# The causal mask added by VectorE in PSUM in place of four TensorE products per group

## Chip, cores and metric

The kernel runs on one core of a Trainium2 chip. The metric is device microseconds of one execution. Engines are called TensorE (PE in the rows, PEld for its weight loads), VectorE (DVE), ScalarE (ACT), GpSimd (POOL) and SyncE (SP).

## What is computed

The input is a batch of 8 sequences of 1024 tokens with 512 features. Each token is embedded, goes through one causal attention layer with 16 heads of 32 features and a residual, and then through a mixture of 32 experts (6 chosen per token, 192 slots each) with a shared expert and another residual. What the change touches is the attention score and its mask:

```
S = einsum('hid,hjd->hij', K, Q) * SCALE          # i: the row, taken from K; j: the summed index, from Q
delta = idx[:, None] - idx[None, :]
decay = where(delta < 0, 0.0, -delta)
S = where(delta < 0, -inf, S) + decay             # nothing is read from the future
C = softmax(S, axis=-1);  attn = C @ V
```

## The kernel before

The program has three parts: `embed`, `attend` and `experts`. The change lies in `attend`, which takes most of the span.

`attend` makes 32 passes: 8 batches, and in each batch 4 passes (`st.g` from 0 to 3, called the first to the fourth pass here), one for each set of 4 heads. A pass has 12 groups (`GROUPS`, index `m`). A group is one tile of 128 summed positions (`j`) against the rows of one half of the sequence (`half`) that are not wholly before it, 512, 384, 256 or 128 columns wide. Groups 0 to 3 are the first half, 4 to 11 the second. In eight of the twelve, 0 to 3 and 8 to 11, the tile lies on the diagonal, so that its first 128 columns need a mask; 4 to 7 need none.

Scores are kept with the summed index on the partitions. For a group, TensorE writes four banks of PSUM, one per head (`scores`): four products of depth 32 (line 1598), four of depth 5 which add the decay and the row's maximum (line 1602), and in a masked group four products of a 128x128 mask with an identity (lines 1605 to 1608). Each head's last product raises `scores_full`. ScalarE takes the exponential of each bank into SBUF (`soften`, line 1064), raising `exp_done`. TensorE then multiplies the exponentials of the group before with the values (`attend_group`, line 1621), and GpSimd adds them up over the groups for the softmax's sum (`add_probs`, line 979); for groups 3 and 11 VectorE does that (`add_narrow`, line 1225).

The row's maximum is made one pass ahead. After the scores of group m of a pass, TensorE makes four row products of the next pass (`row_scores`, line 1574) into banks of the same ring, and VectorE reduces each with the decay to a maximum (`row_maxima`, line 1234). Scores and row products take turns in a ring of six banks: the third row product of a group waits until the first two exponentials of that group are done (`exp_done`), and the third score product of the next group waits for the row maxima before it (`rows_done`). The first score product of a group waits for all four exponentials of the group before it.

Around these, at places written in tables (`PROJECT_AT`, `OUT_AT`, `QUARTER_AT`, `CHOOSE_AT` and others), TensorE makes other products into one further bank, in one of three gaps of a group: A is behind the scores, B behind `attend_group`, C behind the row products. They are the projections of later heads (lines 1558 and 1562) and, from the second batch on, work on the batch before: the output projection (line 1641, first pass only), the turning of rows, the router, the shared expert (lines 1665 and 1673) and the placing of tokens. VectorE has matching work in its own order: normalisation (lines 1264 to 1286), choice of experts (`choose`, lines 1306 to 1319, behind the row maxima of group 8), counting (lines 1324 and 1328, group 10), places (`find_places`, from line 1335, group 11), reciprocals (lines 1249 and 1395), the shared expert's gate (lines 1402 to 1406) and residual sums (lines 1254 and 1410). The first batch has none of this second kind of work.

Every engine runs its instructions in the order of the program. VectorE's order within group m, from `step`, is: the joined maxima if m is 0 or 4 (line 1243); gaps A and B; tail events placed before the row maxima; row maxima of m; `add_narrow`; reciprocals of sums; tail events placed behind; gap C.

Of the kernel before, what the change touches and what calls it, by code (L numbers as in the profile page):

```python
# [21 lines left out]
F32 = mybir.dt.float32  # L22
# [3 lines left out]
ALU = mybir.AluOpType  # L26
# [4 lines left out]
P = 128  # L31
# [6 lines left out]
HG = H // G  # L38
# [3 lines left out]
HALF = T // 2  # L42
# [8 lines left out]
NEG = -1e30  # L51
# [461 lines left out]
ITEMS = HG * N_GROUPS  # L513
RING = 6
N_PROBS = 2
N_UNUSED = HG - 1
NARROW = (3, 11)
WIDE = tuple(m for m in range(N_GROUPS) if m not in NARROW and GROUPS[m][1] > 0)
SOFT_LEAST = 2.0 ** -62
# [126 lines left out]
def attend(nc, io, dram, common):  # L646
    with ExitStack() as ctx:
# [3 lines left out]
        def ps(name):  # L651
            return ctx.enter_context(nc.psum_tensor("a_" + name, [P, 512], F32))

        def sem(name):
            return ctx.enter_context(nc.semaphore("a_" + name))
# [50 lines left out]

        ps_ring = [ps(f"ps_ring{k}") for k in range(RING)]
        ps_heads = ps("ps_heads")
# [42 lines left out]
        def late_part(half):  # L751
# [18 lines left out]

        consts_in, consts_made = sem("consts_in"), sem("consts_made")
        normed_half_in, normed_in = common.normed_half_in, common.normed_in
# [6 lines left out]
        rows_full, rows_done, max_done = sem("rows_full"), sem("rows_done"), sem("max_done")  # L779
        scores_full, exp_done, attended, added, narrow_added = (  # L780
            sem(n) for n in ("scores_full", "exp_done", "attended", "added", "narrow_added"))
        heads_taken, sums_inverted, heads_done = sem("heads_taken"), sem("sums_inverted"), sem("heads_done")
# [57 lines left out]
        def score_bank(m, h):  # L840
            return ps_ring[(2 * HG * m + h) % RING]

        def row_bank(k, h):
# [188 lines left out]
        def _(act):  # L1032
# [14 lines left out]
            def soften(st, m, h):  # L1047

                width = shape(m)[3]
                if h == 0 and GROUPS[m][1] > 0:  # L1050
# [5 lines left out]
                    if k >= 0 or not st.first:  # L1056
# [4 lines left out]
                        else:  # L1061
                            act.wait_ge(narrow_added, len(NARROW) * s + NARROW.index(of) + 1)
                act.wait_ge(scores_full, ITEMS * st.s + HG * m + h + 1)
                nc.scalar.activation(probs_of(m)[:, h, 0:width], score_bank(m, h)[:, 0:width], ACT.Exp).then_inc(exp_done, 1)  # L1064
# [141 lines left out]
        def _(dve):  # L1206
            dve.wait_ge(consts_in, 16 * N_CONSTS)
            nc.vector.tensor_copy(ident_b[:], ident[:])
            nc.vector.tensor_copy(before_b[:], before_f)
            nc.vector.tensor_scalar(mask_b[:], before_f, NEG, None, ALU.mult)  # L1210
            nc.vector.tensor_copy(key_shift[:], key_shift_f)
            nc.vector.tensor_copy(max_cols[:], max_cols_f).then_inc(consts_made, 1)
            dve.wait_ge(consts_made, N_MADE)

            def add_narrow(st, m):
# [230 lines left out]
            def step(st):  # L1446
# [4 lines left out]
                for m in range(N_GROUPS):  # L1451
                    if m == 0:
                        maxima(st.s, 1)
                    if m == HALF_GROUPS and st.rows:
                        maxima(st.s + 1, 0)
                    take_dense(st, m, A, chain)
                    take_dense(st, m, B, chain)
# [91 lines left out]
        def _(pe):  # L1549
# [35 lines left out]
            def scores(st, m):  # L1585

                half, j, i0, width = shape(m)
                masked = j * P == i0
                wait_from_1(pe, exp_done, ITEMS * st.s + HG * m)
# [10 lines left out]
                for h in range(HG):  # L1600
                    dims = slice(h * HD, h * HD + SHIFT)
                    mm = nc.tensor.matmul(score_bank(m, h)[:, 0:width], key_shift[dims, j * P:(j + 1) * P],  # L1602
                                          row_shift[st.g % 2][dims, i0:i0 + width], start=False, stop=not masked)
                    if not masked:
                        mm.then_inc(scores_full, 1)
                if masked:
                    for h in range(HG):
                        nc.tensor.matmul(score_bank(m, h)[:, 0:P], mask_b[:], ident_b[:], start=False,  # L1608
                                         stop=True).then_inc(scores_full, 1)

# [450 lines left out]
```

## Time and profile before

| | |
|---|---|
| median of 3 runs | 3522.24 us (3519.59 to 3523.66) |
| span of the profiled execution | 3573.7 us |
| TensorE matmul busy | 3211.0 us, 90% |
| TensorE weight loads busy | 1661.6 us, 46% |
| VectorE busy | 2111.2 us, 59% |
| GpSimd busy | 1669.2 us, 47% |
| ScalarE busy | 1218.6 us, 34% |

The profiled execution has its own time: its span from first to last instruction is 3573.7 us, longer than the median of the unprofiled runs. Durations of single instructions are read in it. A busy share says how much of the span an engine had an instruction in flight; it does not say which engine the others waited for. The order of starts in the timeline does.

### The profile page before, as it was taken

How to read it: one execution, taken by the hardware profiler on the slowest of the kernel's cores; microseconds unless marked ns; L12 is line 12 of the kernel's file. 1: busy time of each engine (PE TensorE's matmuls, PEld its weight loads, DVE VectorE, ACT ScalarE, POOL GpSimd, SP SyncE). 2: the span in 40 equal slices, each digit the busy share in tenths (PEclk: the TensorE clock that was granted, in tenths of full speed). 3: DMA queues.
4: the chain of work that ended last, by engine and by line, in shares of the span. 5: the costliest groups of instructions: out<-in, count | busy, mean ns of one | idle time of the engine just before them, and what ended most of it. 6: DMA issues, size and time to landing. Idle time of an engine off the chain costs nothing. (4 is left out here: it accounts for less than half of the span.)

```text
span 3573.7 us, 61644 instructions
## 1 busy us (share of the span) xinstructions
PE 3211.0 (90%) x20366; PEld 1661.6 (46%) x20366; DVE 2111.2 (59%) x5862; ACT 1218.6 (34%) x2823; POOL 1669.2 (47%) x924
## 2 busy tenths in 40 slices
PE   4567999999999999999999999999999998787997
PEld 2333434444444444444444444444444444355775
DVE  6853344466646664666466646664666467655655
ACT  3661333333333332333233323333333233311111
POOL 5740345355435553555355535553555356543332
PEclk8878999999999999999999999999999998878999
DMA  5872300112121101010101010101010100206996
GB/s 178 307 267 63 108 31 1 45 48 79 52 75 34 37 14 57 16 37 13 55 19 37 13 55 19 37 13 55 19 37 13 54 19 13 77 1 184 258 256 146
DMA packets 123825, 253.64 MB, mean 71 GB/s; under 512 B 38844, under 2 KB 41532, under 8 KB 121072
## 3 DMA queue, kind: packets, MB, share of 16 engines
q1 hardware_dynamic: 79168, 200.36, 16.8%
q0 software_dynamic: 44048, 49.26, 5.4%
q8 instruction: 169, 2.77, 0.3%
q14 instruction: 152, 1.25, 0.1%
q10 hardware_dynamic: 288, 0.00, 0.0%
HBM read 144.61 MB, written 202.16 MB: 97 GB/s over the span
## 5 line engine op out<-in xcount | busy, mean ns | idle before, releaser
L979 POOL TENSOR_TENSOR a_first_probs<-a_first_probs,a_probs 128x2048 f32<-128x2048 f32 (+2 forms) x256 | 950.3, 3712 | 936.8 <-ACT a_probs L1064 845.1
L1234 DVE CUSTOM_DVE_ANT_0 a_unused<-a_ps_ring,a_work 128x512 bf16<-128x512 f32 (+3 forms) x1536 | 779.1, 555 | 818.1 <-PE a_ps_ring L1574 814.0
L1064 ACT ACTIVATE a_probs<-a_ps_ring 128x512 f32<-128x512 f32 (+3 forms) x1280 | 508.4, 473 | 373.5 <-PE a_ps_ring L1608 266.8
L1598 PE MATMUL a_ps_ring<-a_k_t,a_q_t 32*128 32x512 f32 (+3 forms) x3072 | 434.1, 535 | 87.3 <-DVE a_row_max L1234 64.3
L1574 PE MATMUL a_ps_ring<-a_q_t,a_k_t 32*128 32x512 f32 (+3 forms) x3072 | 389.1, 545 | 14.5 <-DVE a_row_max L1234 12.5
L990 POOL DMA_INDIRECT d_slots<-a_rows,a_place_i x349 | 347.1, 994 | 78.8 <-issue 70.7
L986 POOL TENSOR_TENSOR a_attn_t<-a_attn_t,a_sum_inv 128x512 f32<-128x512 f32 x64 | 81.9, 1280 | 483.6 <-DVE a_sum_inv L1249 483.5
L1598 PEld LDWEIGHTS a_ps_ring<-a_k_t,a_q_t 32*128 32x128 f32 x3072 | 153.8, 184 | 288.2 <-issue 128.3
L1574 PEld LDWEIGHTS a_ps_ring<-a_q_t,a_k_t 32*128 32x128 f32 x3072 | 144.0, 188 | 281.8 <-issue 255.4
L1621 PE MATMUL a_ps_heads<-a_probs,a_values 128*32 128x512 f32 (+3 forms) x2560 | 265.6, 488 | 0.0
L1562 PE MATMUL a_ps_dense<-a_work,a_q_w 128*128 128x512 f32 x512 | 242.0, 616 | 16.4 <-PEq L142 7.5
L1558 PEld LDWEIGHTS a_ps_dense<-a_v_w,a_work 128*128 128x128 f32 x2048 | 234.4, 192 | 37.1 <-issue 36.2
L1562 PE MATMUL a_ps_dense<-a_work,a_k_w 128*128 128x512 f32 x512 | 237.8, 607 | 12.0 <-ACT a_rows_t L1099 9.1
L1558 PE MATMUL a_ps_dense<-a_v_w,a_work 128*128 128x128 f32 x2048 | 246.5, 279 | 1.6 <-ACT a_k_t L1044 0.9
L1064 ACT ACTIVATE a_first_probs<-a_ps_ring 128x512 f32<-128x512 f32 x256 | 135.8, 606 | 322.5 <-PE a_ps_ring L1608 299.5
L1249 DVE RECIPROCAL a_sum_inv<-a_sum_inv 128x128 f32<-128x128 f32 x256 | 229.7, 928 | 1.8 <-ACT a_sum_inv L1083 1.8
L1641 PE MATMUL a_ps_dense<-a_o_w,a_attn_t 128*128 128x512 f32 x448 | 209.7, 611 | 5.2 <-issue 4.0
L1973 POOL DMA_INDIRECT out<-x_y,x_index x64 | 90.5, 1414 | 232.4 <-DMA out<-x_y,x_index 115.7
L1673 PE MATMUL a_ps_dense<-a_sd,a_inner_t 128*128 128x512 f32 x224 | 151.6, 813 | 47.5 <-DVE a_gate_up L1335 42.4
L1602 PE MATMUL a_ps_ring<-a_row_shift,a_key_shift 5*128 5x512 bf16 (+3 forms) x1536 | 166.1, 328 | 0.0
L1562 PEld LDWEIGHTS a_ps_dense<-a_work,a_q_w 128*128 128x128 f32 x512 | 94.1, 194 | 145.4 <-issue 116.4
L1562 PEld LDWEIGHTS a_ps_dense<-a_work,a_k_w 128*128 128x128 f32 x512 | 92.4, 190 | 135.3 <-issue 116.5
(284 smaller groups left out, 4364.4 us busy)
## 6 DMA issues: line engine op xcount, KB each, us to landing
d_hidden<-e_hidden SPq DMA_DIRECT2D x7, 2048.0 KB, 8.2
d_normed_t<-e_normed_t SPq DMA_DIRECT2D x7, 2048.0 KB, 12.2
a_work<-d_normed_t SPq DMA_DIRECT2D x7, 2048.0 KB
a_hidden<-d_hidden SPq DMA_DIRECT2D x56, 256.0 KB, 2.8
out<-a_hidden SPq DMA_DIRECT2D x56, 256.0 KB
d_slots<-a_rows SPq DMA_DIRECT2D x32, 408.8 KB, 5.9
x_rows<-d_slots SPq DMA_DIRECT2D x32, 408.8 KB
x_w_gate<-w_gate SPq DMA_DIRECT2D x16, 512.0 KB
```

The costliest lines, as they stand in the source:

```text
L979: nc.gpsimd.tensor_tensor(total_of, total_of, probs_of(m)[:, :, 0:width], ALU.add).then_inc(added, 1)
L990: nc.gpsimd.indirect_dma_start(slot_rows, bass.IndirectOffsetOnAxis(ap=place_i[:, j, choice:choice + 1], axis=0), rows[:, j, :], None, bou ...
L1064: nc.scalar.activation(probs_of(m)[:, h, 0:width], score_bank(m, h)[:, 0:width], ACT.Exp).then_inc(exp_done, 1)
L1234: nc.vector.tensor_tensor_reduce(unused[:, (HG * k + h) % N_UNUSED, 0:width], row_bank(k, h)[:, 0:width], decay[:, at:at + width], 1.0, NE ...
L1249: nc.vector.reciprocal(sum_inv[half][:, cols], sum_inv[half][:, cols]).then_inc(sums_inverted, 1)
L1558: mm = nc.tensor.matmul(use.bank[:, t * P:(t + 1) * P], normed_t[:, c, tile * P:(tile + 1) * P], w[:, c, g * P:(g + 1) * P], start=(c == 0 ...
L1562: mm = nc.tensor.matmul(use.bank[:], w[:, c, g * P:(g + 1) * P], normed_t[:, c, half_cols(half)], start=(c == 0), stop=(c == DC - 1))
L1574: nc.tensor.matmul(row_bank(k, h)[:, 0:width], k_t[g][dims, i * P:(i + 1) * P], q_t[g][dims, j0:j0 + width], start=True, stop=True).then_i ...
L1598: nc.tensor.matmul(score_bank(m, h)[:, 0:width], q_t[st.g][dims, j * P:(j + 1) * P], k_t[st.g][dims, i0:i0 + width], start=True, stop=False)
L1602: mm = nc.tensor.matmul(score_bank(m, h)[:, 0:width], key_shift[dims, j * P:(j + 1) * P], row_shift[st.g % 2][dims, i0:i0 + width], start= ...
L1621: mm = nc.tensor.matmul(ps_heads[dims, at], values[g][:, j, dims], probs_of(m)[:, h, 0:width], start=(j == 0), stop=(j == last_j))
L1641: mm = nc.tensor.matmul(use.bank[:], attn_t[:, g, i * P:(i + 1) * P], o_w[:, g, :], start=(g == 0), stop=(g == G - 1))
```

## The change

VectorE adds the mask. For each masked group it makes two operations, each over two neighbouring PSUM banks (two heads), 128 columns of each, in place: scores plus a 128x128 mask in SBUF, repeated for the two banks. They stand in VectorE's order just ahead of gap A of the group, so behind everything of the group before. ScalarE's exponential of a masked group waits for `masked` instead of `scores_full`. TensorE's four mask products are left out; the depth-5 products now raise `scores_full` in every group. The mask itself is turned (it was a weight before, it is an addend now) and made once by two operations. The six ring banks are allocated as three pairs; their order is the same.

```
+MASKED = tuple(m for m in range(N_GROUPS) if GROUPS[m][0] * HALF <= GROUPS[m][1] * P)
...
-        ps_ring = [ps(f"ps_ring{k}") for k in range(RING)]
+        ps_pairs = [ctx.enter_context(nc.psum_tensor(f"a_ps_ring{k}", [P, 2, 512], F32)) for k in range(RING // 2)]
+        ps_ring = [ps_pairs[k // 2][:, k % 2, :] for k in range(RING)]
...
+        def score_pair(m, pair):
+            return ps_pairs[(2 * HG * m + 2 * pair) % RING // 2]
...
-                act.wait_ge(scores_full, ITEMS * st.s + HG * m + h + 1)
+                if m in MASKED:
+                    act.wait_ge(masked, HG // 2 * (len(MASKED) * st.s + MASKED.index(m)) + h // 2 + 1)
+                else:
+                    act.wait_ge(scores_full, ITEMS * st.s + HG * m + h + 1)
...
-            nc.vector.tensor_scalar(mask_b[:], before_f, NEG, None, ALU.mult)
+            nc.vector.tensor_tensor(mask_b[:], before_f, ident[:], ALU.add).then_inc(mask_step, 1)
+            dve.wait_ge(mask_step, 1)
+            nc.vector.tensor_scalar(mask_b[:], mask_b[:], -NEG, NEG, ALU.mult, ALU.add)
...
+            def mask_scores(st, m):
+
+                for pair in range(HG // 2):
+                    dve.wait_ge(scores_full, ITEMS * st.s + HG * m + 2 * pair + 2)
+                    diagonal = score_pair(m, pair)[:, :, 0:P]
+                    nc.vector.tensor_tensor(diagonal, diagonal, mask_b[:].unsqueeze(1).broadcast_to((P, 2, P)),
+                                            ALU.add).then_inc(masked, 1)
...
+                    if m in MASKED:
+                        mask_scores(st, m)
                     take_dense(st, m, A, chain)
...
-                masked = j * P == i0
...
-                                          row_shift[st.g % 2][dims, i0:i0 + width], start=False, stop=not masked)
-                    if not masked:
-                        mm.then_inc(scores_full, 1)
-                if masked:
-                    for h in range(HG):
-                        nc.tensor.matmul(score_bank(m, h)[:, 0:P], mask_b[:], ident_b[:], start=False,
-                                         stop=True).then_inc(scores_full, 1)
+                                          row_shift[st.g % 2][dims, i0:i0 + width], start=False, stop=True)
+                    mm.then_inc(scores_full, 1)
```

## Rows read from the trace of the kernel before

**Rows 1.** The page, part 1: busy microseconds, share of the span, instructions.

```profile
PE 3211.0 (90%) x20366; PEld 1661.6 (46%) x20366; DVE 2111.2 (59%) x5862; ACT 1218.6 (34%) x2823; POOL 1669.2 (47%) x924
```

**Rows 2.** Lines by form, TensorE: busy, mean ns of one, idle before.

```profile
L1608 PE MATMUL a_ps_ring<-a_ident_b,a_mask_b 128*128 128x128 bf16 x1024 | 104.7, 226 | 0.0
```

**Rows 3.** Timeline, second pass, groups 8 and 9: start, length, engine.

```profile
1509.43 0.40 PE L1608 MATMUL a_ps_ring<-a_ident_b,a_mask_b 128*128 128x128 bf16 x4
...
1509.70 2.06 ACT L1064 ACTIVATE a_probs<-a_ps_ring 128x512 f32<-128x512 f32 x4 [0.85 <-PE a_ps_ring L1608]
...
1509.71 0.49 DVE L1406 TENSOR_SCALAR a_inner_t<-a_inner_t 128x256 f32<-128x256 f32 x1
...
1509.76 1.06 PE L1621 MATMUL a_ps_heads<-a_probs,a_values 128*32 128x512 f32 x8
...
1510.76 0.57 PE L1574 MATMUL a_ps_ring<-a_q_t,a_k_t 32*128 32x128 f32 x8
...
1511.93 4.51 POOL L979 TENSOR_TENSOR a_first_probs<-a_first_probs,a_probs 128x2048 f32<-128x2048 f32 x1 [1.84 <-ACT a_probs L1064]
...
1514.79 1.74 DVE L1308 TENSOR_TENSOR a_soft_w<-a_soft_w,a_soft 128x64 f32<-128x64 f32 x1
...
1516.20 1.64 ACT L1064 ACTIVATE a_probs<-a_ps_ring 128x384 f32<-128x384 f32 x4
...
1517.26 0.71 PE L1574 MATMUL a_ps_ring<-a_q_t,a_k_t 32*128 32x256 f32 x8
...
1517.94 0.18 DVE L1319 FIND_INDEX8 a_late_top_at<-a_top,a_soft 128x8 uint32<-128x32 f32 x1
```

**Rows 4.** Lines by form, VectorE.

```profile
L1254 DVE TENSOR_TENSOR a_work<-a_ps_dense,a_work 128x512 f32<-128x512 f32 x28 | 19.4, 692 | 79.7 <-PE a_ps_dense L1641 79.7
...
L1335 DVE TENSOR_TENSOR a_gate_up<-a_is_top,a_ps_dense 128x384 f32<-128x384 bf16 x28 | 15.4, 551 | 22.1 <-PE a_ps_dense L1687 12.5 <-remote 9.6
```

**Rows 5.** Timeline, second pass, groups 10 and 11.

```profile
1521.67 0.71 PE L1598 MATMUL a_ps_ring<-a_k_t,a_q_t 32*128 32x256 f32 x8
...
1522.31 2.02 DVE L1324 TENSOR_TENSOR a_is_top<-a_experts_row,a_late_top_at 128x384 bf16<-128x384 f32 x1
...
1526.18 0.38 PE L1598 MATMUL a_ps_ring<-a_k_t,a_q_t 32*128 32x128 f32 x2 [1.50 <-DVE a_row_max L1234]
...
1529.54 0.56 DVE L1335 TENSOR_TENSOR a_gate_up<-a_is_top,a_ps_dense 128x384 f32<-128x384 bf16 x1 [1.34 <-remote]
...
1530.23 3.42 PE L1673 MATMUL a_ps_dense<-a_sd,a_inner_t 128*128 128x512 f32 x4 [2.41 <-DVE a_gate_up L1335]
```

**Rows 6.** Timeline, second pass, groups 1 and 2.

```profile
1464.18 0.17 DVE L1272 TENSOR_SCALAR a_variance<-a_moments 128x2 f32<-128x2 f32 x1
...
1464.71 0.71 PE L1574 MATMUL a_ps_ring<-a_q_t,a_k_t 32*128 32x256 f32 x8
...
1465.52 3.42 POOL L979 TENSOR_TENSOR a_first_probs<-a_first_probs,a_probs 128x1536 f32<-128x1536 f32 x1 [17.18 <-ACT a_probs L1064]
...
1468.65 0.31 DVE L1277 TENSOR_TENSOR a_square<-a_rstd 128x2 f32<-128x2 f32 x1
...
1469.60 1.27 DVE L1286 TENSOR_SCALAR a_rows<-a_hidden,a_moments,a_rstd 128x512 f32<-128x512 f32 x2
...
1471.08 0.93 PE L1574 MATMUL a_ps_ring<-a_q_t,a_k_t 32*128 32x384 f32 x8
```

**Rows 7.** Timeline, third pass, groups 0 and 1.

```profile
1538.55 0.22 DVE L1243 TENSOR_TENSOR a_max_cols<-a_row_max 128x16 bf16<-128x16 f32 x1
...
1539.26 0.49 PE L1574 MATMUL a_ps_ring<-a_q_t,a_k_t 32*128 32x128 f32 x4 [0.23 <-ACT a_first_probs L1064]
...
1543.53 0.71 PE L1574 MATMUL a_ps_ring<-a_q_t,a_k_t 32*128 32x256 f32 x8
...
1543.55 1.29 DVE L1264 BATCH_NORM_STATS2 a_stats<-a_hidden 128x6 f32<-128x512 f32 x2 [2.99 <-issue]
```

**Rows 8.** Timeline, first pass, group 8.

```profile
1423.78 0.29 DVE L1406 TENSOR_SCALAR a_inner_t<-a_inner_t 128x256 f32<-128x256 f32 x1
...
1426.82 0.50 PE L1574 MATMUL a_ps_ring<-a_q_t,a_k_t 32*128 32x128 f32 x8
```

**Rows 9.** Stretches: engines busy, then granted clock and DMA.

```profile
1531.00:1532.00 1.00, 1.00 (x2) 0.34 (x1) 0.93 (x9) 0.00 (x0) 0.00 (x0) 0.50 0.06 16
```

More of the change, by code:

```diff
@@ L769, in attend @@
         late_parts = [late_part(half) for half in range(2)]
-        consts_in, consts_made = sem("consts_in"), sem("consts_made")
+        consts_in, consts_made, mask_step = sem("consts_in"), sem("consts_made"), sem("mask_step")
         normed_half_in, normed_in = common.normed_half_in, common.normed_in
@@ L779, in attend @@
         rows_full, rows_done, max_done = sem("rows_full"), sem("rows_done"), sem("max_done")
-        scores_full, exp_done, attended, added, narrow_added = (
-            sem(n) for n in ("scores_full", "exp_done", "attended", "added", "narrow_added"))
+        scores_full, masked, exp_done, attended, added, narrow_added = (
+            sem(n) for n in ("scores_full", "masked", "exp_done", "attended", "added", "narrow_added"))
         heads_taken, sums_inverted, heads_done = sem("heads_taken"), sem("sums_inverted"), sem("heads_done")
```

## Prediction, made before the changed kernel was run

> **What bounds the kernel now.** I read the page's part 1 first, then the instructions grouped by line, then the timeline of single groups. Part 1 shows TensorE busy for 90% of the span and VectorE for 59% [rows 1], which looks like a spare engine taking work from a full one. The four mask products are small: 104.7 us of busy time for 1024 of them [rows 2], and as they overlap their neighbours, the next product starts 0.33 us after the first of the four (1509.43 to 1509.76, [rows 3]). With 8 masked groups in each of 32 passes that is 256 x 0.33 = 84 us of TensorE's time.
>
> The averages hide the order. TensorE's third row product of a group waits for the group's first two exponentials, and VectorE's work of the group before stands ahead of the new operations. So two times decide in each masked group: when VectorE is through with the group before, and when TensorE wants the second exponential. The reader is to compare them in the timeline. TensorE already stands still for VectorE in places: 1.50 us ahead of the scores of group 11 and 2.41 us ahead of a product behind it [rows 5].
>
> **One new operation.** VectorE adds 128x256 from PSUM with one operand in SBUF. The same kind took 692 ns for 512 elements and 551 for 384, with a bf16 operand [rows 4]; the same slope gives 0.41 for 256. I take 0.42 for one and 0.77 for the pair, an estimate: neighbours overlap a little. No row writes PSUM from VectorE. As bounds stand 0.22, an operation of 128x16 (1538.55, [rows 7]), and 0.69, one of twice the size [rows 4]. I stay at 0.42, as shape and source are those of the nearest rows. That the mask is made by two operations instead of one happens once and is left out.
>
> Two waits are new. VectorE waits for the scores with its gap work and the row maxima of the same group queued behind, and TensorE's next scores wait for those maxima. ScalarE waits for the mask with the other exponentials and the evacuations of the gaps queued behind.
>
> There is one way in which it could be far dearer. Line 1308, a tensor_tensor of 64 elements with both operands in SBUF, took 1.74 us and ended at 1516.53, just after GpSimd's addition (1511.93 plus 4.51 is 1516.44) [rows 3]: it was held. The Trainium skill (SBUF — State Buffer, "Who interferes with whom") says that a VectorE instruction with two SBUF inputs contends with a GpSimd instruction that reads SBUF, and one with at most one SBUF input does not. The trace agrees on the first half; by the second the mask operations are not held, and otherwise one could last up to the addition's 4.5 us. My sum does without it, since the rows of 0.55 and 0.69 us have one operand in PSUM too and kept their length.
>
> **First pass of a batch, group 8.** VectorE is free at 1424.07. Two masks and two exponentials of 512 (half of 2.06 us, [rows 3], with 0.05 of overlap: 1.08) end near 1425.7; the third row product is due 0.2 after 1426.82, less 0.33 [rows 8]. All hidden, because other products stand between: gain 0.33. So for six of this pass's masked groups. In groups 10 and 11 VectorE has the row maxima, counting and places back to back, TensorE waits for it, and the pair of group 11 is pure length: +0.77. The pass: -6 x 0.33 + 0.77 = -1.2 us.
>
> **Second pass, groups 8 to 11.** Group 8: scores are complete at about 1509.5 without the mask, but VectorE is free only at 1510.20. First mask to 1510.62, first exponential at 1510.67 (before 1509.70), second done at 1511.75. The third row product, 0.2 into its row, stood at 1510.97; it now stands near 1511.8, so TensorE loses 0.83. All exponentials end 0.97 later, and so does GpSimd's addition (1517.4). [rows 3]
>
> Group 9: `choose` is ahead of its masks, and within it line 1308 is held until GpSimd's addition ends. All of it moves by 0.97, from 1518.12 to 1519.1. Mask to 1519.5, two exponentials of 384 (0.87, about half of 1.64) to 1520.44. The third row product stood at 1517.58; now 1520.5: +2.9. [rows 3]
>
> Group 10: its scores began at 1521.67 and now at 1524.6; the masks fit in at 1525.4 when the scores are done, and TensorE loses nothing more (+2.6 with the 0.33). But the counting of line 1324 comes behind the masks, at 1526.2 instead of 1522.31, +3.9. It took 2.02 us, part of it held, so I allow 0.9 of recovery: +3. The row maxima behind it are what TensorE waits for at 1526.18, so TensorE is at +3 too. Group 11: its two masks stand ahead of line 1335, for which the product at 1530.23 waits: +0.77. Sum for the four groups: +3.8. Bounds: +2.6, if the 1.34 us in which VectorE sat ahead of line 1335 swallow the pair and the counting recovers 1.3, and +4.7 without any recovery. [rows 5]
>
> **Second pass, groups 0 to 3.** Group 0 is hidden behind a projection, -0.33. Group 1: the statistics of the batch before, started by a load and so not earlier, end at 1464.35; mask to 1464.77, second exponential 0.92 later at 1465.7. The third row product stood at 1465.03: +0.7. Group 2: the exponentials of group 1 now end near 1467.2, so GpSimd's addition of 3.42 us runs to 1470.7 instead of 1468.94. Line 1277 behind it has both operands in SBUF; it ended with that addition before (1468.96) and will again. The normalisation that ended at 1470.87 ends at 1472.6, the mask at 1473.0, the second exponential at 1473.75. The third row product stood 0.43 after 1471.08: +2.3. Group 3 has VectorE free: -0.33. Sum +2.0, bounds 0 (if the loads come early) and 4. [rows 6] The whole pass: +5.8. The fourth has the same work in the same groups: +5.8.
>
> **Third pass.** No projection stands in group 0. VectorE is free at 1538.77, the second exponential ends at 1540.32, the third row product stood at 1539.26: +1.1. Group 1: the statistics, tied to their load, end at 1544.84 and the variance about 0.6 later; mask to 1545.87, second exponential at 1546.8; the third row product stood 0.3 after 1543.53: +3.0. [rows 7] Group 2 as in the second pass, but started later: +0.6; group 3: -0.33. So +3.3, and with groups 8 to 11 +7.1.
>
> **Sum.** A batch with work of the one before: -1.2 + 5.8 + 7.1 + 5.8 = 17.5 us. Seven of the eight batches have it: 122 us. The first batch has no such work on VectorE; there the intrinsic delay (0.42 + 0.05 for a mask operation, less the 0.17 that a mask product took, against 0.33) gives +0.2 in the wide groups and -0.3 in the narrow: about 0. The profiled execution would be 3573.7 + 122 = 3696; scaled to the median (3522.24 / 3573.7 = 0.986) the time is 3522 + 120, say 3640 us.
>
> **The rivals.**
> *TensorE's time is the time.* Every mask is hidden as in the first pass, and all 84 us come back: 3522 - 83 = 3440 us; if only the intrinsic delay counts, about 3490. For it: 90% busy. Against it: VectorE's end at 1510.20 and 1518.12, after the scores they would mask. It decides if VectorE is free by then in the second to fourth passes, which the rows contradict. Chance 0.05.
>
> *The delays overlap.* TensorE's lateness lets VectorE and the loads catch up in the next group more than I allow, and groups 8 to 11 cost 1.5 and groups 0 to 3 half: about 21 x 1.5 + 7 x (1 + 1.6 + 1) - 8 = 49 us, 3570 us. For it: waits already there could swallow some. Against: groups 8 to 11 leave VectorE no pause. Chance 0.16.
>
> *The clock falls more often.* At 1531 the granted clock is 0.50 [rows 9], the 1.2 GHz level, after a wait of 2.41 us; four records of the product then took 3.42 us [rows 5], half of it the clock's. If waits of 2 to 3 us in groups 1, 2 and 9 bring another such fall or two in each of 21 passes, it costs 21 x 1.7 to 21 x 3.4: 36 to 71 us more, 3675 to 3710. Operations of 0.69 instead of 0.42 would cost about as much. Chance 0.17.
>
> *VectorE sets the pace throughout.* Then 512 operations of 0.385 on average, 197 us, are the price: 3715 us. VectorE's idle 41% speaks against. The Trainium skill (Perfetto Trace Analysis, "Identifying the Most-Contended Engine") says that matmul busy time is no good measure of TensorE, and weight-load busy time is; by that VectorE's 59% is above TensorE's 46% and the change loads the wrong engine, on the side of this rival. Chance 0.03.
>
> **How the numbers follow.** My forecast, 3590 to 3690, has 0.57; the rivals 0.05, 0.16, 0.17 and 0.03; 0.02 is left for no change, a balance by accident. The range of 8 in 10 is 3565 to 3725: below it lie the faster side and a part of the overlapping case, above it the clock with dear operations. Counting 0.2% as what a measurement can tell: slower 0.93, same 0.02, faster 0.05.
>
> **What would show it.** Grouped by line, the new VectorE operation has 512 instances of about 0.42 us; 0.7 would move me up. In the exponentials' rows most of the idle time is ended by VectorE, not TensorE. TensorE's row products, whose waits for ScalarE were 0.23 us in the third pass [rows 7], show waits of 1 to 3 us in groups 1, 2, 8 and 9 of the second to fourth passes, and none in the first. The product ahead of which TensorE waited 2.41 us waits longer. First passes get shorter, the first batch stays. The forecast is wrong if VectorE's additions start within 0.1 us of the scores' end, or if `choose` ends no later than before.

## The result, and the profile after

The changed kernel took 3690.68 us (median of 4 runs, 3687.40 to 3701.54), the kernel before 3522.95 us beside it: a ratio of 1.0475, 95% interval 1.0459 to 1.0492, slower by 168 us. The time lies in the predicted range and 51 us above the predicted 3640. It is just past the upper end of the forecast's own 3590 to 3690, and inside the 3675 to 3710 of the rival in which the clock falls more often.

The profiled execution of before that the prediction rests on was unusually long (span 3573.7 us); a second one, the run `before_again` below, has 3526.1 us. Traces are compared with that one from here on. The changed kernel's profiled execution has a span of 3699.8 us at a mean granted clock of 0.930 (`before_again`: 0.949). The page of the changed kernel, part 1:

```profile
PE 3269.2 (88%) x19334; PEld 1670.0 (45%) x19342; DVE 2287.0 (62%) x6375; ACT 1211.9 (33%) x2823; POOL 1666.6 (45%) x924
```

and its instructions grouped by line and form (busy, mean ns of one, then idle before and what ended it):

```profile
L1230 DVE TENSOR_TENSOR a_ps_ring<-a_ps_ring,a_mask_b 128x256 f32<-128x256 f32 x512 | 194.2, 424 | 150.7 <-PE a_ps_ring L1621 150.2
L1072 ACT ACTIVATE a_first_probs<-a_ps_ring 128x512 f32<-128x512 f32 x256 | 135.7, 606 | 311.1 <-DVE a_ps_ring L1230 286.1 <-PE a_ps_ring L1621 20.0 <-remote 5.0
L1326 DVE TENSOR_TENSOR a_soft_w<-a_soft_w,a_soft 128x64 f32<-128x64 f32 x28 | 51.9, 1853 | 1.0
```

Beside [rows 1], TensorE has the 1024 mask products fewer and is busy longer, 3269 us against 3211. The new operation has the predicted number and length: 512 of 424 ns. ScalarE's idle time ahead of these exponentials is ended by VectorE. The held operation of `choose` (line 1326, line 1308 of the kernel before) takes 1.85 us on average, 1.34 in `before_again`.

Groups 8 and 9 of the second pass of the fourth batch, timeline of the changed kernel (start, length, engine):

```profile
1542.46 0.49 DVE L1424 TENSOR_SCALAR a_inner_t<-a_inner_t 128x256 f32<-128x256 f32 x1
1542.88 0.74 DVE L1230 TENSOR_TENSOR a_ps_ring<-a_ps_ring,a_mask_b 128x256 f32<-128x256 f32 x2
...
1543.32 2.06 ACT L1072 ACTIVATE a_probs<-a_ps_ring 128x512 f32<-128x512 f32 x4 [1.73 <-DVE a_ps_ring L1230]
...
1544.46 0.49 PE L1594 MATMUL a_ps_ring<-a_q_t,a_k_t 32*128 32x128 f32 x4 [0.80 <-ACT a_probs L1072]
...
1545.55 4.52 POOL L984 TENSOR_TENSOR a_first_probs<-a_first_probs,a_probs 128x2048 f32<-128x2048 f32 x1 [2.71 <-ACT a_probs L1072]
...
1547.88 2.28 DVE L1326 TENSOR_TENSOR a_soft_w<-a_soft_w,a_soft 128x64 f32<-128x64 f32 x1
...
1549.28 0.34 PE L1621 MATMUL a_ps_ring<-a_row_shift,a_key_shift 5*128 5x384 bf16 x4
...
1551.67 0.75 DVE L1230 TENSOR_TENSOR a_ps_ring<-a_ps_ring,a_mask_b 128x256 f32<-128x256 f32 x2
1552.12 1.64 ACT L1072 ACTIVATE a_probs<-a_ps_ring 128x384 f32<-128x384 f32 x4 [2.31 <-DVE a_ps_ring L1230]
...
1553.05 0.70 PE L1594 MATMUL a_ps_ring<-a_q_t,a_k_t 32*128 32x256 f32 x4 [1.80 <-ACT a_probs L1072]
```

Against [rows 3], the chain is the predicted one. VectorE reaches the masks of group 8 only after the shared expert's gate (1542.88), so the third row product waits 0.80 us. The exponentials end later, GpSimd's addition with them, and line 1326 is held until that addition ends (1545.55 plus 4.52 is 1550.07; the operation ends at 1550.16). The scores of group 9 are complete near 1549.6, yet their masks start at 1551.67, and TensorE waits 1.80 us.

The table gives, from the traces, the time from one group's first score product to the next one's: changed kernel less `before_again`, medians over the six batches 1 to 6 (the first is batch 0). Groups 4 to 7 differ by 0.00 in every pass.

| pass | 0 | 1 | 2 | 3 | 8 | 9 | 10 | 11 | whole pass | predicted |
|---|---|---|---|---|---|---|---|---|---|---|
| first | +1.49 | -0.33 | +0.32 | -0.33 | 0.00 | -0.18 | -0.01 | +0.91 | +1.9 | -1.2 |
| second | 0.00 | +0.46 | +1.43 | +0.18 | +0.88 | +3.78 | -0.01 | +0.23 | +6.9 | +5.8 |
| third | +1.01 | +2.75 | +0.05 | -0.21 | +0.88 | +3.77 | -0.01 | +1.29 | +9.5 | +7.1 |
| fourth | 0.00 | +0.46 | +1.43 | +0.18 | +0.88 | +2.14 | -0.01 | +0.78 | +6.0 | +5.8 |

The difference of the two traces, 173.7 us, is made up so: batches 1 to 6 take 2269.3 us instead of 2126.6 (+142.6); from the start of the last batch to the end it is +32.8; up to the start of batch 1, -1.8.

Batches 1 to 6 as one stretch, the changed kernel and then `before_again`: length, then busy time of TensorE, its weight loads, VectorE, ScalarE, GpSimd, then granted clock.

```profile
619.61:2888.87 2269.26, 2096.50 (x12964) 1005.71 (x12960) 1454.15 (x4300) 758.76 (x1848) 1058.19 (x528) 0.95 0.11 35
...
621.37:2748.01 2126.64, 2045.92 (x13733) 995.32 (x13727) 1335.09 (x3916) 761.10 (x1848) 1061.68 (x528) 0.97 0.11 37
```

TensorE stands still for 172.8 us there instead of 80.7, which is 92 of the 142.6 us. In the other 51 us it is busy longer, with fewer products and a lower granted clock.

Shorter stretches of the changed kernel, in the same columns. The first two rows are both group 9 with the same work, in the fourth pass of batch 2 and in the second pass of batch 3. The third is group 1 of the third pass of batch 3.

```profile
1349.81:1358.73 8.92, 7.12 (x62) 4.83 (x61) 7.46 (x21) 2.81 (x7) 5.98 (x3) 1.00 0.00 0
1548.53:1559.07 10.54, 8.74 (x61) 6.46 (x60) 7.46 (x21) 2.81 (x7) 7.52 (x5) 0.84 0.01 2
...
1578.59:1588.91 10.32, 10.32 (x44) 3.39 (x44) 6.01 (x21) 2.85 (x8) 3.43 (x1) 0.68 0.10 29
```

and three of `before_again`, group 9 of the second pass, and group 1 of the third pass in the one batch of the six where it took 9.14 us and in one of the five where it took 7.56:

```profile
1495.32:1502.08 6.76, 6.76 (x65) 4.77 (x64) 6.21 (x19) 2.82 (x7) 6.03 (x4) 1.00 0.01 1
...
1520.23:1529.37 9.14, 9.14 (x49) 3.42 (x49) 5.39 (x18) 2.96 (x8) 3.43 (x1) 0.81 0.21 59
...
1878.00:1885.56 7.56, 7.56 (x49) 2.98 (x49) 4.50 (x8) 2.67 (x6) 3.43 (x1) 1.00 0.22 70
```

Group 9 contains 1.80 us without TensorE at either clock (8.92 less 7.12, 10.54 less 8.74). That is the wait, and with the full clock the group is 2.1 us longer than before. Where the clock then falls, it costs 1.6 us more. In all 18 places (three passes in each of six batches) the group takes one of these two times: six times 8.89 to 8.92 us and twelve times 10.52 to 10.54. Group 1 of the third pass has no wait at all: TensorE is busy for all of its 10.32 us, at a granted clock of 0.68.

### The profile page after: what moved, and what is told of

The parts are those of the page before. It is cut to its first block and busy times, and to the rows that moved or that the text cites. A ratio compares the mean times of both kernels' runs of the same rounds, so it can differ in the third digit from the quotient of the medians.

```text
span 3699.8 us, 59801 instructions
## 1 busy us (share of the span) xinstructions
PE 3269.2 (88%) x19334; PEld 1670.0 (45%) x19342; DVE 2287.0 (62%) x6375; ACT 1211.9 (33%) x2823; POOL 1666.6 (45%) x924
## 5 line engine op out<-in xcount | busy, mean ns | idle before, releaser
L1594 PE MATMUL a_ps_ring<-a_q_t,a_k_t 32*128 32x512 f32 (+3 forms) x3072 | 481.2, 558 | 96.9 <-ACT a_probs L1072 69.4
L1617 PE MATMUL a_ps_ring<-a_k_t,a_q_t 32*128 32x512 f32 (+3 forms) x3072 | 441.8, 549 | 83.5 <-DVE a_row_max L1252 44.0
L1594 PEld LDWEIGHTS a_ps_ring<-a_q_t,a_k_t 32*128 32x128 f32 x3072 | 183.1, 191 | 419.1 <-issue 263.5
L1230 DVE TENSOR_TENSOR a_ps_ring<-a_ps_ring,a_mask_b 128x256 f32<-128x256 f32 x512 | 194.2, 424 | 150.7 <-PE a_ps_ring L1621 150.2
L1578 PEld LDWEIGHTS a_ps_dense<-a_v_w,a_work 128*128 128x128 f32 x2048 | 255.5, 207 | 37.1 <-issue 36.2
L1578 PE MATMUL a_ps_dense<-a_v_w,a_work 128*128 128x128 f32 x2048 | 267.7, 294 | 1.6 <-ACT a_k_t L1049 0.9
L1687 PE MATMUL a_ps_dense<-a_sd,a_inner_t 128*128 128x512 f32 x224 | 160.7, 856 | 59.9 <-DVE a_gate_up L1353 59.1
```

What stands on the lines that cost most here:

```text
L1230: nc.vector.tensor_tensor(diagonal, diagonal, mask_b[:].unsqueeze(1).broadcast_to((P, 2, P)), ALU.add).then_inc(masked, 1)
L1578: mm = nc.tensor.matmul(use.bank[:, t * P:(t + 1) * P], normed_t[:, c, tile * P:(tile + 1) * P], w[:, c, g * P:(g + 1) * P], start=(c == 0 ...
L1594: nc.tensor.matmul(row_bank(k, h)[:, 0:width], k_t[g][dims, i * P:(i + 1) * P], q_t[g][dims, j0:j0 + width], start=True, stop=True).then_i ...
L1617: nc.tensor.matmul(score_bank(m, h)[:, 0:width], q_t[st.g][dims, j * P:(j + 1) * P], k_t[st.g][dims, i0:i0 + width], start=True, stop=False)
```

## The experiments

**The theories.** *Order*: VectorE's program order puts each mask behind other work, the exponentials and row products are late, GpSimd's additions shift and hold VectorE's small operations. *Length*: the new operations simply cost VectorE, or the chain, their own 0.42 us. *Holds*: what is lost is lost only because GpSimd holds VectorE. Besides these stands the forecast's own premise, that TensorE gains 84 us when the mask products go.

**before_again** is the kernel before, unchanged.

> The kernel before, profiled once more. Its first profiled execution took 3573.7 us against a median of 3523 us unprofiled, while the changed kernel's took 3699.8 against 3691. If those 50 us belong to that one execution, a second profile has a span near 3525 us, and the difference to the changed kernel's trace grows from 126 to some 165 us; the passes then show where. If profiling always lengthens the kernel before, the span is near 3570 again.

Measured: 3527.84 us, span 3526.1, clock 0.949. The first profiled execution, 48 us longer, was the odd one. Its group 2 was 0.6 longer in the first, second and fourth passes, and its row for line 1335 ended 9.6 us of idle time by "remote" [rows 4], which this one does not have. Why is open.

**no_mask** leaves the mask out altogether, on both engines (and the decay, whose constants are set to zero); everything else stays as before.

```
-                masked = j * P == i0
+                masked = False
...
```

> The kernel before without the four mask products, and no mask in their place (the mask and the decay are left out of the result). It shows what TensorE's 84 us are worth by themselves. If TensorE's time is the time, 3523 - 83 = 3440 us. My theory is that part of it cannot be used, since in group 0 of the second pass and group 8 of the first the next product waits for the one bank of the dense products: about 3475 us.

Measured: 3545.12 us, ratio 1.0058 (1.0041 to 1.0075). With 84 us less work and nothing in its place the kernel is slower, by 20 us; neither 3440 nor 3475 was right. The masked groups do get shorter, by 0.18 to 0.33 us each in most places, but group 11 gets longer by 0.7, 2.4, 3.3 and 3.0 us in the four passes, and group 1 of the third pass by 1.3. The timeline of no_mask in groups 10 and 11 of the second pass:

```profile
1503.01 4.26 DVE L1324 TENSOR_TENSOR a_is_top<-a_experts_row,a_late_top_at 128x384 bf16<-128x384 f32 x1
...
1503.24 1.31 POOL L986 TENSOR_TENSOR a_attn_t<-a_attn_t,a_sum_inv 128x512 f32<-128x512 f32 x1
...
1504.47 2.37 POOL L979 TENSOR_TENSOR a_first_probs<-a_first_probs,a_probs 128x1024 f32<-128x1024 f32 x1
...
1509.10 0.58 PE L1598 MATMUL a_ps_ring<-a_k_t,a_q_t 32*128 32x128 f32 x2 [4.25 <-DVE a_row_max L1234]
```

and the same place in `before_again`:

```profile
1502.72 2.02 DVE L1324 TENSOR_TENSOR a_is_top<-a_experts_row,a_late_top_at 128x384 bf16<-128x384 f32 x1
...
1503.01 1.31 POOL L986 TENSOR_TENSOR a_attn_t<-a_attn_t,a_sum_inv 128x512 f32<-128x512 f32 x1
...
1504.47 2.49 POOL L979 TENSOR_TENSOR a_first_probs<-a_first_probs,a_probs 128x1024 f32<-128x1024 f32 x1 [0.15 <-ACT a_probs L1064]
...
1506.59 0.38 PE L1598 MATMUL a_ps_ring<-a_k_t,a_q_t 32*128 32x128 f32 x2 [1.50 <-DVE a_row_max L1234]
```

Before, GpSimd paused 0.15 us between its two operations, and the counting (line 1324) was through soon after. Without the mask products the exponentials are earlier, GpSimd has no pause (its row shows no idle time), and the counting stays held until the second operation ends (1504.47 plus 2.37 is 1506.84; the counting ends at 1507.27). TensorE then waits 4.25 us instead of 1.50. The 18 instances in the second to fourth passes of batches 1 to 6 all go the same way: 2.00 to 2.34 us in `before_again`, with the pause, and 4.26 to 4.61 in no_mask, without it. The saving turned into a hold, and the premise "84 us come back if the masks are hidden" falls.

**narrow_mask** keeps the changed kernel's order and waits, but each mask operation covers 2 columns per bank instead of 128 (the rest of the mask, and the decay, are left out).

```
-                    diagonal = score_pair(m, pair)[:, :, 0:P]
+                    diagonal = score_pair(m, pair)[:, :, 0:2]
...
```

> The changed kernel with each mask operation over 2 columns of each bank instead of 128 (the rest of the mask and the decay are left out of the result). Order and waits are those of the changed kernel, the length goes from 0.42 to some 0.1 us. By the theory of the order (the mask stands behind VectorE's other work, and the exponentials behind the mask) most of the loss stays: 3600 to 3640 us. By the theory of the length (VectorE's 200 us of added time is the loss) it is back at 3475 to 3500 us.

Measured: 3625.0 us, 1.0301 (1.0261 to 1.0340). An operation fell from 424 to 163 ns, yet the kernel is still 100 us above the kernel before beside it (3525.44). Group 9 still loses 2.7 to 3.5 us. With the shorter operation 68 of the 168 us go: length is the smaller part.

**spend** is the kernel before, with two VectorE reductions (0.46 us each in its trace) at the places of the new operations; TensorE keeps its mask products. The reductions wait for the scores, and nobody waits for them.

```
+                    if m in MASKED:
+                        spend(st, m)
                     take_dense(st, m, A, chain)
...
```

> The kernel before, masks on TensorE, with two VectorE operations of about 0.4 us per masked group at the place of the changed kernel's mask operations, with the same wait for the scores; nobody waits for them. By the theory of the order only the stretch where TensorE already waited for VectorE gets longer, 2 to 3 us in the second to fourth passes: 3570 to 3590 us. By the theory of the length the loss is the changed kernel's 168 us plus the 0 to 84 us that TensorE no longer gets back: over 3690 us.

Measured: 3563.55 us, 1.0106 (1.0084 to 1.0129): +38 us, below what had been expected for order by 6. VectorE's time alone, in the right places, makes less than a quarter of the loss; the rest comes when ScalarE and TensorE wait for its result. Only group 11 (+0.1 to +1.7) and groups 1 to 3 of the third pass (+1.6, -0.7 and -0.4) changed. The +1.6 is not clearly VectorE's: the group takes 9.14 us in spend, the time that it took in one batch of `before_again` at the lower clock, and in five of six batches of hybrid (below), whose third pass is that of the kernel before.

**after_moved** is the changed kernel with four pieces of VectorE's work placed behind the next group's masks instead of ahead of them; **before_moved** makes the same moves in the kernel before.

```
-STATS_AT = {True: (2, 1), False: (0, 1)}
-NORMALISE_AT = {True: (3, 1), False: (1, 1)}
+STATS_AT = {True: (2, 1), False: (1, 0)}
+NORMALISE_AT = {True: (3, 1), False: (2, 0)}
...
-CHOOSE_AT = {True: (8, 1), False: (8, 1)}
+CHOOSE_AT = {True: (8, 1), False: (9, 0)}
...
-GATE_AT = {True: ((7, 1), (10, 1)), False: ((7, 1), (10, 1))}
+GATE_AT = {True: ((7, 1), (10, 1)), False: ((8, 0), (10, 1))}
```

> The changed kernel with four pieces of VectorE's other work moved by half a group in the second to fourth passes, so that they stand behind the masks of the next group instead of ahead of them: the statistics (group 0 to 1), the normalisation (1 to 2), the first gate (7 to 8) and the choice of experts (8 to 9). The masks and their number stay. By the theory of the order, groups 1, 2, 8 and 9 of these passes lose their 5 to 7 us each pass and most of the loss goes: 3570 to 3610 us. By the theory of the length it stays: near 3690 us.

> The kernel before with the same four moves, the masks on TensorE: the control for the moved kernel. Nothing waits for this work in groups 1, 2, 8 and 9, so it stays at 3515 to 3535 us. If the moves by themselves gain 20 us or more, the moved kernel's gain is not the masks'.

Measured: after_moved 3582.48 us, 1.0161 (1.0146 to 1.0177); before_moved 3525.94, 1.000 (0.999 to 1.001). The moves are worth nothing to the kernel before and 108 us to the changed one: the loss falls from 168 us to 54 (the kernel before beside it: 3528.95). Group 9 of the second pass in after_moved:

```profile
1515.30 0.34 PE L1621 MATMUL a_ps_ring<-a_row_shift,a_key_shift 5*128 5x384 bf16 x4
...
1515.70 0.76 DVE L1230 TENSOR_TENSOR a_ps_ring<-a_ps_ring,a_mask_b 128x256 f32<-128x256 f32 x2 [2.08 <-PE a_ps_ring L1621]
...
1516.95 0.22 DVE L1326 TENSOR_TENSOR a_soft_w<-a_soft_w,a_soft 128x64 f32<-128x64 f32 x1
...
1517.72 3.84 PE L1578 MATMUL a_ps_dense<-a_v_w,a_work 128*128 128x128 f32 x32
```

VectorE now waits for the scores (2.08 us) instead of the reverse, the masks start as the scores end, and line 1326 takes 0.22 us behind GpSimd's addition. The group loses 0.17 us instead of 3.78, and the V projection is back at 3.84 us. What stays are above all groups 0 and 1 of the third pass (+1.0 and +2.6). In group 0 the masks stand behind the joined maxima (line 1261, not moved), and a row product waits 1.57 us for the exponentials. In group 1 the masks are not late any more:

```profile
1542.48 0.63 PE L1621 MATMUL a_ps_ring<-a_row_shift,a_key_shift 5*128 5x384 bf16 x4
...
1543.07 0.76 DVE L1230 TENSOR_TENSOR a_ps_ring<-a_ps_ring,a_mask_b 128x256 f32<-128x256 f32 x2 [1.72 <-PE a_ps_ring L1621]
...
1541.04:1551.20 10.16, 10.16 (x44) 3.40 (x44) 5.81 (x19) 2.96 (x8) 4.07 (x2) 0.69 0.10 29
```

VectorE waits for the scores there, and yet the group (the last row, a stretch as above) takes 10.16 us, with TensorE busy throughout at a granted clock of 0.69.

**before_short** and **after_short** are the two kernels with GpSimd's addition cut to 8 columns (most of the sums over the exponentials, and the decay, are left out), so that it hardly holds VectorE.

```
-                    total_of, total_of, probs_of(m)[:, :, 0:width], ALU.add).then_inc(added, 1)
+                    total_of[:, :, 0:8], total_of[:, :, 0:8], probs_of(m)[:, :, 0:8], ALU.add).then_inc(added, 1)
...
```

> The kernel before with GpSimd's additions of the exponentials cut to 8 columns each (the rest of the softmax's sum, and the decay, are left out of the result), so that they hardly hold VectorE. The holds of 1.5 us each in the choice and the counting go in the second to fourth passes: 3440 to 3490 us. It is the base for the next kernel.

> The changed kernel with the same cut of GpSimd's additions (the same parts left out of the result). By the theory of the order the masks still stand behind VectorE's own work: at least 100 us slower than the kernel before with that cut. If most of the loss is made by GpSimd's holds, which the later exponentials move, the difference falls to under 60 us.

Measured: 3469.29 us (0.9838, 0.9806 to 0.9871) and 3576.1 (1.0140, 1.0106 to 1.0173). The change still costs 107 us without the long additions, so holds are not the whole of it, though 61 of the 168 us go with them. By group, 2 (-0.03 in the second and fourth passes) and 9 (+0.17) lose next to nothing now: there lateness needs both the order and the hold. Group 11 pays instead (+1.8 to +2.5). The shares of the experiments overlap: 68 us went with the length, 61 with the holds and 108 with the order, more than 168 together. Line 1326 by form, in after_short:

```profile
L1326 DVE TENSOR_TENSOR a_soft_w<-a_soft_w,a_soft 128x64 f32<-128x64 f32 x28 | 6.3, 225 | 1.0
L1230 DVE TENSOR_TENSOR a_ps_ring<-a_ps_ring,a_mask_b 128x256 f32<-128x256 f32 x512 | 195.0, 426 | 114.8 <-PE a_ps_ring L1621 113.3
```

The same operation took 1853 ns beside full additions, and 225 here. The mask operation took 424 and 426. The Trainium skill (SBUF — State Buffer, "Who interferes with whom") says that a VectorE instruction with two SBUF inputs contends with a GpSimd instruction that reads SBUF, and one with a single SBUF input does not. These rows agree on both halves.

**no_mask_count** and **before_count** move the counting of the second to fourth passes from group 10 to behind group 9, out of the place where no_mask showed it held; the first also leaves out the mask and the decay.

```
-COUNT_AT = {True: (10, 0), False: (10, 0)}
+COUNT_AT = {True: (10, 0), False: (9, 1)}
```

> The kernel without any mask (mask and decay left out of the result), with the counting of the chosen experts moved from group 10 to behind the row maxima of group 9 in the second to fourth passes. Without masks the kernel was 20 us slower than before, and its trace has the counting's first operation (two SBUF operands) at 4.26 us beside GpSimd's additions, against 2.02. If that hold is what eats TensorE's freed time in group 11, the move frees it: 3460 to 3490 us. If the loss comes from something else (less work, so the clock falls sooner), it stays near 3545 us.

> The control: the kernel before, masks on TensorE, with the same move of the counting. Its hold was 1.5 us, part of it in front of the row maxima that TensorE waits for: 3500 to 3520 us if it goes, 3523 if the counting is only held elsewhere.

Measured: no_mask_count 3477.77 us, 0.9856 (0.9821 to 0.9890); before_count 3500.01, 0.9921 (0.9896 to 0.9945). Taking the mask away cost 20 us ahead of this move and gains 22 us behind it, and the move alone makes the kernel before faster by 0.8%. Even so only 22 of the 84 us come back. In batches 1 to 6 of the two traces TensorE is busy for 43 us less without the masks and stands still for 24 us more, so more than half of what was freed became waits.

**hybrid** lets VectorE mask only where it stands idle when the scores are done: groups 1, 2, 3 and 9 of the first pass in batches with work of the one before, and in the first batch groups 1, 2, 3 and 11 of its first pass and 1 and 11 of the others. TensorE masks elsewhere. **hybrid_count** adds the move of the counting.

```
+def on_vector(st):
+    if st.t is None:
+        return (1, 2, 3, 11) if st.g == 0 else (1, 11)
+    return (1, 2, 3, 9) if st.g == 0 else ()
...
+                if masked:
+                    for h in range(HG):
+                        nc.tensor.matmul(score_bank(m, h)[:, 0:P], ident_b[:], mask_b[:], start=False,
+                                         stop=True).then_inc(scores_full, 1)
```

> VectorE masks only where the changed kernel's groups got shorter: groups 1, 2, 3 and 9 of the first pass of a batch with tail work, and in the first batch groups 1 and 11 of each pass and 2 and 3 of the first. TensorE masks the rest (with its operands exchanged, so that one mask serves both). From the groups' differences, 7 x 1.1 + 4 us less: 3512 us against 3523. If removing TensorE's products only moves the wait elsewhere, as without any mask, it is 3520 to 3530 us.

> VectorE masks only in the groups that they made shorter (groups 1, 2, 3 and 9 of the first pass with tail work, a few groups of the first batch), TensorE masks elsewhere, and the counting moved to group 9 in the second to fourth passes. If the two gains add, the counting's 28 us and the hybrid's 0 to 10 us (its first batch alone was 6 us shorter in the trace): 3490 to 3500 us against 3523 to 3528 before. If the freed TensorE time of the hybrid only becomes another wait, it stays at the 3500 us of the moved counting.

Measured: hybrid 3523.27 us, 0.9991 (0.9980 to 1.0002), no change that can be told and not the 3512 hoped for; hybrid_count 3483.54, 0.9879 (0.9863 to 0.9896), below the 3490 to 3500 expected. That is the fastest version that leaves nothing out, 1.2% below the kernel before. It gains 41 us where its two parts gave 6 and 28. Part of the surplus is in group 11 of the fourth pass: -2.1 us with both edits, -0.4 with the move alone, 0.0 with hybrid alone. Why they add up to more there was not pursued.

## Why the prediction was right or wrong

**The direction held, and the mechanism in the main.** The prediction was that VectorE's order, not its load, decides. after_moved shows it: the same operations, behind less work, cost 54 us instead of 168. The Trainium skill (Perfetto Trace Analysis, "Identifying the Most-Contended Engine") says that matmul busy time is a poor measure of how close TensorE is to its limit, that weight-load busy time is among what to use instead, and that the engine of highest occupancy is to be optimised first: here VectorE (60% in `before_again`, weight loads 47%). no_mask agrees with the first part (TensorE 91% busy in `before_again`, and 84 us less work gained nothing). The last is not borne out: spend added 96 us of VectorE work in batches 1 to 6, the change 119, and spend cost 38 us in all.

**The other rivals.** That TensorE's time is the time falls with no_mask. That VectorE sets the pace throughout falls with groups 4 to 7, which take what they took, and with spend. That the delays overlap more than allowed falls with the fourth pass, where the terms together came in full.

**Group by group.** In the fourth pass, where the clock did not fall in group 9 in five of six batches, +6.0 us stands against +5.8. Its terms: group 8 +0.88 (predicted +0.83); group 9 +2.14 (2.9 - 0.83 = 2.07); groups 10 and 11 +0.77 (3.8 - 2.9 = 0.9); groups 0 to 3 together +2.07 (predicted +2.0). The last agreement is partly luck: taken singly the forecast comes to -0.33, +1.0, +1.6 and -0.33, and 0.00, +0.46, +1.43 and +0.18 were measured.

**The step that failed is the clock**, which was set aside as a rival (0.17) and left out of the sum. In the changed kernel, the two microseconds in which TensorE waits for group 9's exponentials, and the next four (stretches, columns as above):

```profile
1551.00:1553.00 2.00, 0.25 (x4) 0.00 (x0) 1.85 (x11) 0.88 (x3) 0.23 (x1) 1.00 0.02 0
1553.00:1555.00 2.00, 1.95 (x13) 1.62 (x14) 1.16 (x7) 0.76 (x2) 1.07 (x1) 0.87 0.04 8
1555.00:1557.00 2.00, 2.00 (x12) 2.00 (x11) 2.00 (x2) 0.00 (x0) 2.00 (x1) 0.50 0.00 0
```

TensorE had worked 0.25 of 2 us; then, in the middle of the V projection, the granted clock is 0.50, the 1.2 GHz level. Four groups carry the new falls in the median batch: group 9 of the second pass (3.78 less the 2.14 of the full clock, 1.64), the same in the third (1.63), group 1 of the third (2.75) and group 0 of the first (1.49; there some batches of before have it too). That is 7.5 us a batch, 45 of the 142.6 us in batches 1 to 6, an estimate; the least sure part is group 0 of the first pass, which takes 9.7 or about 11.3 us in both kernels and differs by only 0.64 in the mean of the six batches. It is what the rival of 36 to 71 us over the whole kernel described. Forecast and rival both happened; they were no alternatives. Without the 45 us the six batches would stand at +98, against 6 x 17.5 = 105 in the sum. The mean granted clock fell from 0.949 to 0.930, worth at most 79 us of full-speed time over the whole span (3699.8 x 0.070 less 3526.1 x 0.051); TensorE stood still in part of it.

**Group 1 of the third pass: wrong cause.** The prediction had the second exponential late by 3.0 us, behind the statistics; as 1.1 of that came from group 0, the group's own share was 1.9. The difference is 2.75, and no row product waits there. Timeline of the changed kernel:

```profile
1577.61 0.49 PE L1594 MATMUL a_ps_ring<-a_q_t,a_k_t 32*128 32x128 f32 x4 [1.57 <-ACT a_first_probs L1072]
...
1582.61 0.76 DVE L1230 TENSOR_TENSOR a_ps_ring<-a_ps_ring,a_mask_b 128x256 f32<-128x256 f32 x2
...
1584.15 1.20 PE L1594 MATMUL a_ps_ring<-a_q_t,a_k_t 32*128 32x256 f32 x8
```

The masks are late as predicted (1582.61). TensorE does not notice, because it is itself slow: after the 1.57 us wait in group 0 its clock fell, and the products in between took long enough to cover the lateness. All eight row products of group 1 start together with no idle time ahead of them. after_moved settles it: with the same 1.57 us wait in group 0 and the masks of group 1 in time, the group still lost 2.6 us. The loss of group 0 costs twice.

**The first pass did not gain.** Six groups were to give 0.33 us each; groups 1 and 3 did, 9 gave 0.18, 8 nothing, 2 lost 0.32, and group 0 shows its clock. In 2 and 8 the next product has another wait behind the scores, as in these rows of the changed kernel's timeline, where the output projection waits for the one dense bank:

```profile
1395.18 0.66 ACT L1072 ACTIVATE a_probs<-a_ps_ring 128x256 f32<-128x256 f32 x2 [4.75 <-DVE a_ps_ring L1230]
...
1395.72 0.60 ACT L1096 ACTIVATE a_row_shift<-a_ps_dense 128x512 bf16<-128x512 f32 x1
...
1396.38 3.70 PE L1655 MATMUL a_ps_dense<-a_o_w,a_attn_t 128*128 128x512 f32 x8 [0.44 <-ACT a_row_shift L1096]
...
1452.62 3.70 PE L1655 MATMUL a_ps_dense<-a_o_w,a_attn_t 128*128 128x512 f32 x8 [0.23 <-ACT a_values L1077]
```

In group 2 ScalarE empties that bank (line 1096) only behind two exponentials that waited for the mask: the second of the two new waits that the prediction names, and counted at nothing in this pass. In `before_again` neither projection waits. The pair in group 11 cost +0.91 (predicted 0.77), and the rest is group 0's clock. So -1.2 became +1.9.

**Groups 10 and 11 of the second pass stayed below the value taken**: +0.2 us together, where 0.9 was forecast (3.8 less 2.9). The counting recovered, and the pair of group 11 fell into an idle time that stood ahead of the place operation (1.34 us in [rows 5], 0.52 in `before_again`). The timeline of the changed kernel there:

```profile
1560.62 0.55 DVE L1342 TENSOR_TENSOR a_is_top<-a_experts_row,a_late_top_at 128x384 bf16<-128x384 f32 x1
...
1565.33 0.74 DVE L1230 TENSOR_TENSOR a_ps_ring<-a_ps_ring,a_mask_b 128x256 f32<-128x256 f32 x2
...
1565.99 0.54 DVE L1353 TENSOR_TENSOR a_gate_up<-a_is_top,a_ps_dense 128x384 f32<-128x384 bf16 x1
```

The counting (line 1342), moved by the lateness out of GpSimd's way, takes 0.55 us instead of 2.02: one hold longer, another gone. Line 1353 follows the masks directly.

**Smaller misses.** Group 3 of the second and fourth passes lost 0.18 where it was to gain 0.33; a likely reason, not tested, is that a 128-column group has little to hide its mask and exponential behind. The last batch, costed like the others at 17.5 us, took +32.8 to the end of the kernel, 15 of the 51 us by which the sum was short. Its fourth pass alone loses 19 us in groups 0 to 10, with no next pass left to compute for; that its missing products would have covered the waits is argued, not shown. The first batch, put at about 0, took 1.8 us less up to the start of batch 1; the terms named for it (0.42 + 0.05 - 0.17 - 0.33) give -0.03 a group, not the +0.2 and -0.3 beside them. Row products of the second pass waited 0.59, 0.80 and 1.80 us in groups 2, 8 and 9, where 1 to 3 us were forecast for groups 1, 2, 8 and 9, and not at all in the first pass of the batch looked at, as forecast.

**Open.** Whether work placed into TensorE's short waits would keep the clock up was not tried, and nor was why the same wait in group 9 brought the lower clock in twelve places of 18 and not in the other six.

## What to carry to other kernels

Before moving work to an engine that looks idle, find in the timeline when that engine reaches the new instruction and when the consumer wants the result: the place in its order decides, and moving other work behind the new instruction can be worth more than shortening it. Cost a new wait of TensorE together with the slower clock that may follow it, not as an alternative. Check also whether time saved on the busy engine can be used at all: a kernel with the work left out answers that in one run, and may show, as no_mask did, that the next thing to fix is somewhere else.

## What was not expected of the hardware

One VectorE operation, the counting, with both operands in SBUF, took 0.55 us alone, 2.02 when GpSimd paused 0.15 us between two operations, and 4.26 when it did not pause. Making TensorE's part shorter removed the pause, and the kernel became slower.

The clock made short waits dear: a wait of 1.80 us cost 2.1 us where the granted clock stayed at 1.00 and 3.8 where it fell, with the same instructions in both.
